# A first-layer attention whose mask, slope and row maximum enter the scores by a bf16 product

## What was changed

The mask, the slope times the distance and, in `att0`, the negated row maximum are put into one bf16 product of 128 rows for each head: `pick` (identity rows for the mask, one row for the head's maximum, three bf16 parts of the slope and three of slope times row) times `posk` or `posq`. This product opens the accumulation in PSUM. The heads' scores follow with 64 rows each, even heads on the lower and odd heads on the upper half of the array, in turns, into two banks. ScalarE takes the exponential straight from PSUM, and VectorE the row maxima of two heads in one reduction per tile. The zeroed key operands and the second copy of the bias table go.

```diff
@@ -227,9 +230,13 @@
...
         cosT = table("cosT", [P, T])
         sinT = table("sinT", [P, T])
-        relm = table("relm", [TT, W0])
-        biasf = sb("biasq", [P, H * W2], BF16)
-        biasq = biasf[:, :].rearrange("p (h n) -> p h n", h=H)
+        pick = table("pick", [P, H, TT], U16)
+        pickb = pick[:, :, :].bitcast(BF16)
+        posq = table("posq", [P, W2], U16)
+        posqb = posq[:, :].bitcast(BF16)
+        posk = table("posk", [P, W0], U16)
+        poskb = posk[:, :].bitcast(BF16)
+        ew2f = sb("ew2", [P, NE * 256])
         pos = table("pos", [TT, NCOL, 2])
         valid = table("valid", [TT, NCOL])
@@ -272,17 +277,15 @@
...
-        qk = sb("qk", [P, 16, TP])
+        qk = sb("qk", [P, 12, TP])
         sq = sb("sq", [P, 12, TP])
         syn = [t[:, c, 0:256] for t in (works[0][0], works[0][3]) for c in range(C)]
         qks = sb("qks", [TT, 4, 6])
-        qkb = sb("qkb", [P, 16, T], BF16)
+        qkb = sb("qkb", [P, 12, T], BF16)
         vx = sb("vx", [TT, 3, KV, 64])
         mtok = sb("mtok", [TT, 3, H])
-        shift0 = sb("shift0", [P, T], BF16)
         att = sb("att", [P, 8 * 2 * 256])
-        pre = att[0:TT, 0:2 * W0].rearrange("p (b n) -> p b n", b=2)
         pr0 = att[0:TT, 2 * W0:8 * W0].rearrange("p (b n) -> p b n", b=6)
         pr1 = att[:, :].rearrange("p (h t n) -> p h t n", h=8, t=2)
@@ -763,50 +764,50 @@
...
                 yield
-                for h in range(H):
-                    if h % 8 == 0:
-                        pe.wait_ge(qk0_bf16.sem, qk0_bf16.at(i, 3 + h // 8))
-                    j, g = h // 2, h // 4
-                    if h >= 3:
-                        pe.wait_ge(rowmax0.sem, rowmax0.at(i, h - 2))
-                    for (t0, tn), (k0, kn), kc in zip(TILES, KR0, KC0):
-                        m = mm(PS[0:tn, 5 + h % 3, kc:kc + kn], qkb[:, j, t0:t0 + tn],
-                               qkb[:, 8 + 4 * (h % 2) + g, k0:k0 + kn])
+                for j in range(8):
+                    if j % 4 == 0:
+                        pe.wait_ge(qk0_bf16.sem, qk0_bf16.at(i, 2 + j // 4))
+                    if j >= 2:
+                        pe.wait_ge(rowmax0.sem, rowmax0.at(i, j - 1))
+                    elif j:
+                        pe.wait_ge(qk0_ready.sem, qk0_ready.at(i, 12))
+                    for r in range(2):
+                        mm(PS[0:TT, ROUGH[j % 2] + r, 0:W2], pickb[:, 2 * j + r, :], posqb[:, :], True, False)
+                    for t, ((t0, tn), (k0, kn), kc) in enumerate(zip(TILES, KR0, KC0)):
+                        for r in range(2):
+                            m = mm(PS[0:tn, ROUGH[j % 2] + r, kc:kc + kn], qkb[64 * r:64 * r + 64, j, t0:t0 + tn],
+                                   qkb[64 * r:64 * r + 64, 8 + j // 2, k0:k0 + kn], False, t == 2)
                     m.then_inc(rough0.sem, 1)
-                    if h % 2:
-                        yield
-                pe.wait_ge(rowmax0.sem, rowmax0.at(i, H))
+                    yield
+                pe.wait_ge(rowmax0.sem, rowmax0.at(i, 8))
                 for t, (t0, tn) in enumerate(TILES):
-                    m = pe.transpose(PS[0:H, 4, t0:t0 + tn], mtok[0:tn, t, :], ident[0:tn, 0:tn])
+                    m = mm(PS[96:96 + H, 4, t0:t0 + tn], mtok[0:tn, t, :], ident[0:tn, 0:tn])
                 m.then_inc(max0_turned.sem, 1)
                 yield
...
             def att0(i):
-                def score(h):
-                    j, g = h // 2, h // 4
-                    if h >= 2:
-                        pe.wait_ge(biased0.sem, biased0.at(i, h - 1))
+                def scores(j):
+                    for r in range(2):
+                        mm(PS[0:TT, r, 0:W0], pickb[:, 2 * j + r, :], poskb[:, :], True, False)
                     for t in range(3):
                         (q0, qn), c0 = QR0[t], QC0[t]
-                        o = PS[0:TT, h % 2, c0:c0 + qn]
-                        mm(o, qk[:, 8 + 4 * (h % 2) + g, t * TT:(t + 1) * TT], qk[:, j, q0:q0 + qn], True, False)
-                        m = mm(o, identb[:, h:h + 1].broadcast_to([P, TT]), shift0[:, q0:q0 + qn], False, True)
-                    m.then_inc(scores0.sem, 1)
-
-                score(0)
-                score(1)
+                        for r in range(2):
+                            m = mm(PS[0:TT, r, c0:c0 + qn], qk[64 * r:64 * r + 64, 8 + j // 2, t * TT:(t + 1) * TT],
+                                   qk[64 * r:64 * r + 64, j, q0:q0 + qn], False, t == 2)
+                            if t == 2:
+                                m.then_inc(scores0.sem, 1)
+
+                scores(0)
                 yield
                 for j in range(8):
+                    pe.wait_ge(probs0.sem, probs0.at(i, 2 * j + 2))
                     if j < 7:
-                        score(2 * j + 2)
-                    yield
-                    if j < 7:
-                        score(2 * j + 3)
-                    yield
-
-                    pe.wait_ge(probs0.sem, probs0.at(i, 2 * j + 2))
+                        scores(j + 1)
+                    yield
+                    yield
+
                     if j:
                         pe.wait_ge(y0_copied.sem, y0_copied.at(i, j))
@@ -1171,7 +1172,7 @@
...
                             g, src = 2 * (n - 8) + half, PS[64 * half:64 * half + 64, 4 + n % 3, 0:T]
                             A(qk[0:64, 8 + g, 0:T], src, ACT.Copy)
-                            A(qk[64:P, 12 + g, 0:T], src, ACT.Copy)
+                            A(qk[64:P, 8 + g, 0:T], src, ACT.Copy)
                     A(sq[:, n, 0:T], PS[:, 4 + n % 3, 0:T], ACT.Square).then_inc(qk0_squared.sem, 1)
                     yield
@@ -1180,26 +1181,27 @@
...
                     yield
                 yield
-                act.wait_ge(qk0_ready.sem, qk0_ready.at(i, 8))
-                for r0, n in ((0, 8), (64, 12)):
-                    A(qkb[r0:r0 + 64, n:n + 4, :], qk[r0:r0 + 64, n:n + 4, 0:T], ACT.Copy).then_inc(qk0_bf16.sem, 1)
+                act.wait_ge(qk0_ready.sem, qk0_ready.at(i, 4))
+                A(qkb[:, 8:12, :], qk[:, 8:12, 0:T], ACT.Copy).then_inc(qk0_bf16.sem, 1)
                 yield
                 for n in range(2):
-                    act.wait_ge(qk0_ready.sem, qk0_ready.at(i, 4 * n + 12))
+                    act.wait_ge(qk0_ready.sem, qk0_ready.at(i, 4 * n + 8))
                     A(qkb[:, 4 * n:4 * n + 4, :], qk[:, 4 * n:4 * n + 4, 0:T], ACT.Copy).then_inc(qk0_bf16.sem, 1)
                     yield
                 yield from idle(8)
                 act.wait_ge(max0_turned.sem, max0_turned.at(i, 1))
-                A(shift0[0:H, :], PS[0:H, 4, 0:T], ACT.Copy, scale=-1.0).then_inc(shift0_ready.sem, 1)
+                for (q0, qn), c0 in zip(QR0, QC0):
+                    cp = A(poskb[96:96 + H, c0:c0 + qn], PS[96:96 + H, 4, q0:q0 + qn], ACT.Copy, scale=-1.0)
+                cp.then_inc(shift0_ready.sem, 1)
                 yield
                 yield
...
             def att0(i):
                 def prob0(h):
-                    act.wait_ge(biased0.sem, biased0.at(i, h + 1))
+                    act.wait_ge(scores0.sem, scores0.at(i, h + 1))
                     if h >= 6:
                         act.wait_ge(sums0.sem, sums0.at(i, (h - 6) // 4 + 1))
-                    A(pr0[:, h % 6, :], pre[:, h % 2, :], ACT.Exp).then_inc(probs0.sem, 1)
+                    A(pr0[:, h % 6, :], PS[0:TT, h % 2, 0:W0], ACT.Exp).then_inc(probs0.sem, 1)
                 prob0(0)
@@ -1344,8 +1343,6 @@
...
             w8i, w8m, w8f, w8g = w8x[0].bitcast(I32), w8x[1].bitcast(I32), w8x[2], w8x[3]
-            for h in range(H):
-                setup(V.tensor_scalar(biasq[0:TT, h, :], relq, SLOPES[h], None, ALU.mult))
             setup(V.tensor_copy(identb[:, :], ident[:, 0:H]))
             setup(V.tensor_copy(vlast[:, :, 16:32], ident[0:H, 0:H].unsqueeze(2).broadcast_to([H, H, 16])))
@@ -1467,46 +1461,28 @@
...
                 dve.wait_ge(qk0_wide.sem, qk0_wide.at(i, 1))
                 for n in (8, 9, 10, 11, 0, 1, 2, 3, 4, 5, 6, 7):
-                    for r, m in ((slice(0, P), n),) if n < 8 else ((slice(0, 64), n), (slice(64, P), n + 4)):
-                        V.scalar_tensor_tensor(qk[r, m, 0:T], qk[r, m, 0:T], qkw0[r, n:n + 1],
-                                               PS[r, 4 + n // 8, 0:T], ALU.mult, ALU.mult)\
-                            .then_inc(qk0_ready.sem, 1)
+                    V.scalar_tensor_tensor(qk[:, n, 0:T], qk[:, n, 0:T], qkw0[:, n:n + 1],
+                                           PS[:, 4 + n // 8, 0:T], ALU.mult, ALU.mult).then_inc(qk0_ready.sem, 1)
                     if n % 4 == 3:
                         yield
-                for h in range(H):
-                    wait_next(dve, n_rough, rough0)
-                    for t, ((_, tn), (_, kn), kc) in enumerate(zip(TILES, KR0, KC0)):
-                        o = PS[0:tn, 5 + h % 3, kc:kc + kn]
```

(83 more changed lines are left out.)

## The computation

```python
xq = _rmsnorm(x @ wq.T, q_norm_w)
xk = _rmsnorm(x @ wk.T, k_norm_w)
xv = x @ wv.T
...
rel = pos[None, :] - pos[:, None]
bias = slopes[:, None, None] * rel[None].astype(x.dtype)
masked = (rel > 0) | (rel < -WINDOW)
bias = jnp.where(masked[None], -jnp.inf, bias)
scores = jnp.einsum('bhqd,bhkd->bhqk', q, k) * scale + bias[None]
probs = jax.nn.softmax(scores, axis=-1)
y = jnp.einsum('bhqk,bhkd->bhqd', probs, v)
return y.transpose(0, 2, 1, 3).reshape(bsz, seqlen, N_HEADS * HEAD_DIM) @ wo.T
```

## The kernel as it stood

| What | Before |
|---|---|
| median of 3 runs, us | 6152.58 (6138.93 to 6162.56) |
| profiled execution, its own span, us | 6135.6 |
| TensorE matmul busy, us | 5165.2 (84%) |
| TensorE weight load busy, us | 3767.9 (61%) |
| VectorE busy, us | 3323.9 (54%) |
| ScalarE busy, us | 1643.1 (27%) |
| chain that ended last | TensorE 61%, VectorE 25%, issue 9%, ScalarE 4% |
| one steady round, us from the span's start | 3010.7 to 3185.9 |

### One profiled run, no edit

One profiled execution on the slowest core, in us unless ns is written; L12 is line 12 of the kernel. 1 busy time (PEld: TensorE's weight loads), 2 busy tenths in 40 slices (PEclk: granted clock), 3 DMA queues, 4 the chain that ended last, 5 costly groups with the idle time before them and its releaser, 6 DMA issues.

```text
span 6135.6 us, 101495 instructions
## 1 busy us (share of the span) xinstructions
PE 5165.2 (84%) x35108; PEld 3767.9 (61%) x35108; DVE 3323.9 (54%) x11156; ACT 1643.1 (27%) x3617; POOL 769.8 (13%) x1764
## 2 busy tenths in 40 slices
PE   4788888888888888888888888888888888888567
PEld 3566666666666666666666666666666666665255
DVE  4555555566555555664555556655555555554443
ACT  2232233222322332223223322232233222321100
POOL 1201111111011111110111111101111111000000
PEclk8888899988888999888889898888898988888677
DMA  1000000000000000000000000000000000000000
GB/s 52 4 3 5 3 5 4 5 5 5 3 5 3 5 4 5 5 5 3 5 3 5 4 5 5 5 3 5 3 5 4 5 5 3 3 1 4 24 0 0
DMA packets 19027, 34.42 MB, mean 6 GB/s; under 512 B 3102, under 2 KB 12560, under 8 KB 17856
## 3 DMA queue, kind: packets, MB, share of 16 engines
q1 hardware_dynamic: 10048, 18.85, 1.0%
q10 hardware_dynamic: 8448, 8.42, 0.5%
HBM read 18.78 MB, written 8.50 MB: 4 GB/s over the span
## 4 chain that ended last, share of the span: by engine, by line
PE 61%; DVE 25%; issue 9%; ACT 4%; DMA 0%; DVEq 0%; SPq 0%; POOL 0%; ACTq 0%; POOLq 0%
PE PS L678 60%; DVE t_mtok L1601 3%; DVE t_qkb L1586 2%; DVE t_qk L1471 2%; DVE PS L1480 2%; ACT t_h L1162 1%; DVE t_smalla L1403 1%; DVE t_mtok L1480 1%; DVE t_sq L1572 1%; DVE t_qr L1574 1%; DVE t_rsum L1641 1%; ACT t_qkb L1185 1%; DVE t_y L1499 1%; ACT t_qkb L1189 1%; DVE t_smalla L1404 1%
## 5 line engine op out<-in xcount | busy, mean ns | idle before, releaser
L678 PE MATMUL PS<-t_qk 128*86 128x214 f32 (+2 forms) x3072 | 709.7, 343 | 132.4 <-issue 128.3
L678 PE MATMUL PS<-t_shift,t_identb 128*128 128x256 bf16 (+4 forms) x2592 | 696.1, 270 | 0.0
L678 PE MATMUL PS<-t_qr,t_km 128*128 128x256 f32 x2048 | 647.2, 412 | 17.3 <-ACT t_pqlast L1250 17.3
L678 PEld LDWEIGHTS PS<-t_qk 128*86 128x86 f32 x3072 | 454.8, 183 | 247.0 <-issue 177.8
L1494 DVE SCALAR_TENSOR_TENSOR t_att<-t_relm,PS 86x470 f32<-86x470 f32 x512 | 327.1, 639 | 388.5 <-PE PS L678 349.5
L1202 ACT ACTIVATE t_att<-t_att 86x470 f32<-86x470 f32 x512 | 303.7, 593 | 865.5 <-DVE t_att L1494 828.9
L678 PE MATMUL PS<-t_qkb 128*128 128x256 bf16 (+3 forms) x2560 | 413.6, 289 | 129.9 <-ACT t_qkb L1189 66.9
L1480 DVE CUSTOM_DVE_ANT_0 PS<-PS,t_biasq 86x86 f32<-86x86 f32 (+2 forms) x1536 | 436.0, 352 | 86.7 <-PE PS L678 86.4
L678 PEld LDWEIGHTS PS<-t_qkb 128*86 128x86 bf16 (+2 forms) x2560 | 228.2, 133 | 336.7 <-issue 106.9
L678 PEld LDWEIGHTS PS<-t_qr,t_km 128*128 128x128 f32 x2048 | 349.2, 203 | 118.3 <-issue 25.9
L1628 DVE TENSOR_SCALAR t_km<-t_qr,t_headmask 128x256 f32<-128x256 f32 x512 | 193.8, 409 | 386.2 <-PE PS L678 385.3
(11 more groups left out here) (305 smaller groups left out, 9216.6 us busy)
## 6 DMA issues: line engine op xcount, KB each, us to landing
t_img<-in_x SPq DMA_DIRECT2D x32, 256.0 KB, 2.6
out_tokens<-t_osb ACTq DMA_DIRECT2D x32, 172.0 KB
out_tokens<-t_osb ACTq DMA_DIRECT2D x32, 85.0 KB
t_wq<-in_wq SPq DMA_DIRECT2D x1, 1024.0 KB
t_wo<-in_wo SPq DMA_DIRECT2D x1, 1024.0 KB
t_wq<-in_ew SPq DMA_DIRECT2D x1, 1024.0 KB, 6.9
t_wo<-in_ew SPq DMA_DIRECT2D x1, 1024.0 KB, 9.0
t_biasq<-in_ew SPq DMA_DIRECT2D x1, 1024.0 KB, 12.2
```

The lines of the kernel that those rows point to most:

```text
L678: return pe.matmul(o, l, r, start=start, stop=stop, skip_group_check=loose)
```

## A guess before measuring

TensorE was taken to set the pace, busy 151.87 of 175.2 us a round. Products at -16, VectorE at -5 and waits at +5 gave -16 us a round, about -510 us over 32 rounds: 5640 us, between 5430 and 5900.

## Timing with the edit

Change in run time: +3.4%.

| What | Before | After |
|---|---|---|
| median of 5 runs, us | 6152.58 (6138.93 to 6162.56) | 6369.77 (6342.73 to 6378.22) |
| ratio to before | 1 | 1.0344 (95% interval 1.0318 to 1.0369) |
| profiled execution, its own span, us | 6135.6 | 6340.9 |
| TensorE matmul busy, us (instructions) | 5165.2 (35108) | 5348.0 (34692) |
| VectorE busy, us | 3323.9 | 2843.3 |

The kernel became 3.4% slower. TensorE has fewer products and is busy longer. Of all runs told of here two of one kernel, the changed one with its scores later (5887.13 and 5888.35 us), count as slow ones, and its median of 5843.39 us takes them in; its two fast runs alone give 5784 us. The page of the kernel after: its busy line, the clock by slices, and four of its costliest groups (columns as in the earlier trace rows).

A forecast was written before the change was run, and what follows sets the result against it.

The forecast's parts named there:

- Pairs on row halves overlap, the scores lose 13 us a round.: First layer's float scores: issued in pairs on row halves, their records overlap and 22.2 us a round shrinks by 13.
- The sum of the products, -16 us a round: TensorE's products in both layers: savings and costs of score, shift, wide and rough-score products come to -16 us a round.
- -13 narrow shift products: First layer's scores on TensorE: 48 narrow shift products a round at 0.27 us go, saving 13 us.
- +8 and +8 wide ones: TensorE: 16 wide products replace the shift products and 16 join the rough scores, likelier 0.5 us each, +8 us per group.
- -6 rough scores: Rough scores on TensorE: their own 48 products a round should halve, from about 13 to 7 us.
- VectorE, -5 us a round.: VectorE: bias gone and row maxima in 24 reductions shorten the score-to-exponential chain and the round's end by 5 us.
- Scores now wait for both exponentials, and the woven chains have less to hide behind: +5 us.: Scores wait for the previous pair's exponentials; second layer's woven chains have less TensorE work to hide behind: +5 us a round.
- The strongest way to the other side: Row halves run one behind the other, exponentials stay 5 us uncovered: +5 us a round, 6310 us; slower given 0.05.

## Afterwards

### Why the prediction was wrong

The forecast was 5640 us, 8% faster; measured were 6369.77 against 6152.58 us, 3.4% slower.

**The main cause.** The change made TensorE's work a little shorter but issued it as a lump. The engines' programs are cut into stretches that alternate with those of other parts; the scores of a head pair now come all at once and one stretch earlier, where before the two heads' scores lay in two stretches. That leaves TensorE idle for 2.31 us instead of 1.22 ahead of a chain of VectorE (the second layer's root), and for 112.6 us in all, before 1.1, in waits for exponentials. In 30 of 32 rounds the granted clock falls from 1.00 to 0.50, that is from 2.4 to 1.2 GHz, within the hole at the root, and mostly stays there for 27 or 31 us; before, it did so in one round. TensorE's work right behind the hole, the same in both kernels but for the scores (from the products with the turned roots to those with t_klast), had taken 14.6 us and took 22.4, and over the kernel the time at half clock rose from 1481 to 1986 us. Half of that rise, some 250 us, is an upper estimate of what it costs, and the kernel became 217 us slower: the clock is enough to account for all of the loss. Orders of the same instructions show it. With the same lump put into the kernel before, nothing else changed, it took 6377.40 us, ratio 1.0392. With the lump moved one stretch later in the changed kernel it took 5843.39 us, 4.8% faster than before (4.0% in its highest run), and its 34692 products kept TensorE busy 4868.6 us instead of 5348.0. With one pair of eight put back into the early place, so that the 2.31 us hole returned, it took 6191.45.

**"Pairs on row halves overlap, the scores lose 13 us a round."** The mechanism was right: their records went from 709.7 to 344.0 us, 11.4 us a round.

**The sum of the products, -16 us a round (-13 scores, -13 narrow shift products, +8 and +8 wide ones, -6 rough scores).** This was mis-sized by about six times. It added durations of records, and the records of successive products overlap, as those of one head's scores before show:

```profile
3074.07 0.57 PE L678 MATMUL PS<-t_qk 128*86 128x214 f32 x2
3074.48 0.26 PE L678 MATMUL PS<-t_shift,t_identb 128*86 128x214 bf16 x1
3074.57 0.45 PE L678 MATMUL PS<-t_qk 128*86 128x171 f32 x2
...
3075.22 1.02 PE L678 MATMUL PS<-t_att,t_vx 86*64 86x214 f32 x12
```

A narrow shift product of 0.20 to 0.26 us is followed 0.04 to 0.13 us after its start by the next product. By the starts in the timelines, at a clock of 1.00, a pair's scores with shift took some 2.2 us before (1.15 for the head above, 1.01 to 1.17 for others) and take 1.49 after (3173.03 to 3174.52), and a pair's rough scores took 0.45 (3179.97 to 3180.42) and take 0.82 (3275.00 to 3275.82). So eight pairs save 8 x 0.71 and cost 8 x 0.37: about -2.7 us a round, not -16. (The 0.27 us taken for a narrow shift product was also the mean of a group that holds 1024 wider ones; the narrow ones alone have a mean of 0.26.)

**VectorE, -5 us a round.** Not settled. The row maxima went from 436.0 us (and 209 of accumulator reads) to 315.0, and the bias is gone. The half round with the rough scores fell from 75.65 to 71.52 us, 4.1 us, though TensorE has more to do there; but the granted clock in it rose from 0.91 to 0.98 as well, so how much of the 4.1 is VectorE's own is not shown. The half with the first layer's attention became 12.3 us longer, so nothing of it could be seen there.

**"Scores now wait for both exponentials, and the woven chains have less to hide behind: +5 us."** The direct waits were foreseen well: 112.6 us for exponentials and 33 more at the root are 4.5 us a round. The step that failed is that the sum, and the way to the other side below too, took the granted clock as given, so a fall of the clock stood at nothing; what the runs showed in its place is 505 us more at half clock, 15.8 us a round, which cost up to half of that. A clock of 0.78 at the round's end was known before, but read as a mark of VectorE's stage, and it was not asked what would happen elsewhere once TensorE had less to do between its waits. The Trainium skill, page "TensorE: Matmul & The Clock Gate", section "A second HAM failure mode: psum-queue depth-cycling", tells of a kernel whose TensorE idles briefly between groups of products often enough that its clock swings between the two levels. The trace agrees in kind: waits for exponentials of 0.9 us on average (112.6 us, 128 times) and a hole of 2.31 us, and 1986 us at half clock.

**The strongest way to the other side, 6310 us by row halves in turn and 5 us of uncovered exponentials.** Near in time by luck: the halves do overlap; the exponentials are uncovered for 3.5 us a round, and the clock did the rest.

What stays open is what exactly lets the clock fall. The two kinds of holes don't add up: against the changed kernel with all scores one stretch later, the early place of the pair at the root alone cost 348 us, that of all the others alone 400, and that of all together 526. With the hole at the root filled, the clock still fell behind it: some 6 us behind the root when idle products filled it, mostly some 2 us behind it when the one pair's scores did. And with the lump in the kernel before, the clock fell in 7 of 32 rounds up to 0.9 us ahead of the hole. That the order of the scores decides is shown; which idle stretch lets the clock fall, and at what moment, was not settled.

### What to carry to other kernels

Where TensorE sets the pace and other engines' chains are woven under its work, a change that shortens its products is judged by the idle stretches it leaves as well as by the busy time it saves: look in the timeline at each wait that the shortened work used to cover, and at the granted clock behind it. Size a product by the distance to the next start at full clock, not by the length of its record. And before such a change is given up, move its work to the waits: here one `yield` moved turned 3.4% slower into 4.8% faster.

### What the runs showed that was not expected

The order of the same instructions moved the time by 9%: 6369.77 and 5843.39 us. In the changed kernel a hole of 2.31 us was followed by 30 us at a clock of 0.50, and in those TensorE was busy 29.26 of 29.75 us: a busy engine stayed at half clock. And work that nobody reads can pay: 512 idle products brought the changed kernel from 6369.77 to 6255.88 us, while as many products at the same place cost the kernel before 60 us.
